# Experts' token weights spread by DMA, and order statistics moved between the experts' steps

## The edit

The product with `pick` goes. The token weights `CT` are written to DRAM once, and the queue of SyncE reads each row back 64 times, to the 64 partitions of its expert: four pairs at a time (`QUAD`), one transfer of 512 KB for each half of the partitions, two buffers per slot. VectorE's second product reads that buffer instead of PSUM.

The order statistics of layer 3's weights become a class whose steps, four per bit, are dealt into the experts' order of layer 2, one after each round in which the slots scale. They load the weights themselves before the experts begin, and leave the thresholds in `c.found`. Their counts, totals and instructions are as before; the totals use the PSUM bank that the product with `pick` had in the second slot. Layer 3 has only the perturbation left.

```diff
+class OrderStatistics:
+    BITS = tuple(range(30, -1, -1))
+    BANK = 6
...
+    def steps(self):
+        return [(n, i) for i in range(len(self.BITS)) for n in ("first", "second", "others", "keep")]
+
+    def pe(self, e, step):
+        name, i = step
+        if name == "keep":
+            e.wait_ge(self.counted, i + 1)
+            mm(self.c, self.c.ps[:, self.BANK, 0:len(self.limits)], self.c.ones[:, :], self.count[:, :]).then_inc(self.totals)
+
+    def dve(self, e, step):
+        name, i = step
+        own, found, trial, bit, count = self.c.dve_own, self.c.found, self.trial, self.bit, self.count
+        if name == "keep":
+            e.wait_ge(self.totals, i + 1)
+            e.tensor_tensor(count[:, :], self.c.ps[:, self.BANK, 0:len(self.limits)], self.limit[:, :], ALU.is_le).then_inc(own.up())
+            e.wait_ge(own.sem, own.n)
+            e.tensor_scalar(bit[:, :], count[:, :], float(1 << self.BITS[i]), None, ALU.mult).then_inc(own.up())
+            e.wait_ge(own.sem, own.n)
+            e.tensor_tensor(found[:, :], found[:, :], bit[:, :], ALU.bitwise_or).then_inc(own.up())
+            return
+        e.wait_ge(own.sem, own.n)
+        if name == "first":
+            e.tensor_scalar(trial[:, :], found[:, :], 1 << self.BITS[i], None, ALU.bitwise_or).then_inc(own.up())
+            e.wait_ge(own.sem, own.n)
+        for k in {"first": (0,), "second": (1,), "others": (2, 3)}[name]:
+            t = self.tensors[k][0]
+            for j in (2 * k, 2 * k + 1):
+                last = e.tensor_scalar(self.junk[:, 0:t.shape[1]], t[:, :], trial[:, j:j + 1].bitcast(F32), None, ALU.is_lt, ALU.add,
+                                       accum_out=count[:, j:j + 1])
...
 def l2_moe(c, ins, x, xnT):
...
-        pick = sb("pick", [E, E // 2, 2 * I])
+        QUAD, QUADS = 4, E // 2 // 4
+        spread = [[sb("spread", [P, QUAD, SEQ]) for _ in range(2)] for _ in range(2)]
...
-        c.dve.tensor_copy(pick[:, :, :].rearrange("p a (b i) -> p (a b) i", i=I), c.ident[0:E, 0:E].unsqueeze(2).to_broadcast([E, E, I]))
+        rows, rows_there = c.nc.dram_tensor("l2f_rows", [E, NT], F32).ap(), c.sem("l2f_rows")
+        c.sp.dma_start(rows, CT[:, :]).then_inc(rows_there, 16)
         c.pe.wait_ge(loaded, 64)
+        ranks = OrderStatistics(c, sb, ins)
+        ranks.load(c.sp)
+        ranks.magnitudes(c.dve)
         c.barrier()
...
-        order = [s for r in rounds([list(steps(s)) for s in range(2)], (0, 0)) for s in r]
+        order = []
+        rank_steps = iter(ranks.steps())
+        for r in rounds([list(steps(s)) for s in range(2)], (0, 0)):
+            order += r
+            if r[0][0] == "scale":
+                order += [("rank", s) for s in [next(rank_steps, None)] if s]
...
+        def sp(e):
+            e.wait_ge(rows_there, 16)
+            by_half = rows.rearrange("(p a) n -> a p n", a=2)
+            for n in range(NB // 2 * QUADS):
+                for s in range(2):
+                    b, q = s + 2 * (n // QUADS), n % QUADS
+                    if n >= 2:
+                        e.wait_ge(scaled, nth["scale", (s + 2 * ((n - 2) // QUADS), (n - 2) % QUADS * QUAD + QUAD - 1)])
+                    for a in range(2):
+                        src = by_half[a:a + 1, q * QUAD:(q + 1) * QUAD, b * SEQ:(b + 1) * SEQ].to_broadcast([I, QUAD, SEQ])
+                        e.dma_start(spread[s][n % 2][a * I:(a + 1) * I, :, :], src).then_inc(spread_there[s][n % 2], 16)
...
                     for j, wt in enumerate((wg, wu)):
-                        mm(c, c.ps[:, bk + j, :], wt[:, 2 * p:2 * p + 2, :].rearrange("p a i -> p (a i)"), xs)
-                    mm(c, c.ps[:, bk + 2, :], pick[:, p, :], CT[:, b * SEQ:(b + 1) * SEQ]).then_inc(pair_mm)
+                        i = mm(c, c.ps[:, bk + j, :], wt[:, 2 * p:2 * p + 2, :].rearrange("p a i -> p (a i)"), xs)
+                    i.then_inc(pair_mm)
...
-                    e.tensor_tensor(h[:, :], h[:, :], c.ps[:, bk + 2, :], ALU.mult).then_inc(scaled)
+                    n = b // 2 * QUADS + p // QUAD
+                    e.wait_ge(spread_there[b % 2][n % 2], 32 * (n // 2 + 1))
+                    e.tensor_tensor(h[:, :], h[:, :], spread[b % 2][n % 2][:, p % QUAD, :], ALU.mult).then_inc(scaled)
+                elif name == "rank":
+                    ranks.dve(e, it)
...
 def l3_ffn(c, ins, x, xn, xnT):
...
-            thr = order_statistics(c, pctx, [a[:, :] for a in absolute for _ in range(2)], limits)
+            thr = c.found[:, :].bitcast(F32)
```

More of the change, by code:

```diff
@@ L1710, in output_weights, with __init__, load, magnitudes @@
     return wo
+class OrderStatistics:
+    BITS = tuple(range(30, -1, -1))
+    SPARSITY = 0.1
+    BANK = 6
+    def __init__(self, c, sb, ins):
+        self.c = c
+        w = lambda n: ins["L3_ffn_" + n]
+        F = w("W1").shape[1]
+        FC = F // P
+        self.tensors = [(sb("abs", [P, F]), P * F), (sb("abs", [P, F]), P * F), (sb("abs", [P, FC]), F), (sb("abs", [P, 1]), P)]
+        self.sources = [w("W1"), w("W2").rearrange("(a p) n -> p a n", p=P), column_view(w("b1"), FC), column_view(w("b2"), 1)]
+        self.limits = []
+        for _, n in self.tensors:
+            k = max(1, int(n * self.SPARSITY / 2))
+            self.limits += [k - 1, n - k]
+        n = len(self.limits)
+        self.trial, self.bit = sb("trial", [P, n], I32), sb("bit", [P, n], I32)
+        self.count, self.limit, self.junk = sb("count", [P, n]), sb("limit", [P, n]), sb("junk", [P, F])
+        self.loaded, self.counted, self.totals = (c.sem("ranks_" + s) for s in ("loaded", "counted", "totals"))
+    def load(self, e):
+        for (t, _), src in zip(self.tensors, self.sources):
+            dst = t[:, :].rearrange("p (a n) -> p a n", n=P) if len(src.shape) == 3 else t[:, :]
+            e.dma_start(dst, src, allow_slow_non_contiguous=True).then_inc(self.loaded, 16)
+    def magnitudes(self, e):
+        own = self.c.dve_own
+        e.wait_ge(self.loaded, 16 * len(self.tensors))
+        for t, _ in self.tensors:
+            e.tensor_scalar(t[:, :].bitcast(I32), t[:, :].bitcast(I32), 0x7FFFFFFF, None, ALU.bitwise_and).then_inc(own.up())
+        for j, k in enumerate(self.limits):
+            e.memset(self.limit[:, j:j + 1], float(k)).then_inc(own.up())
+        e.memset(self.c.found[:, :].bitcast(F32), 0.0).then_inc(own.up())
+    def steps(self):
[25 more added lines that the diff above has]
+                                       accum_out=count[:, j:j + 1])
+                if j == len(self.limits) - 1:
+                    last.then_inc(self.counted)
+                else:
+                    last.then_inc(own.up())
+                    e.wait_ge(own.sem, own.n)
@@ L1867, in steps @@
             yield ended
-        order = [s for r in rounds([list(steps(s)) for s in range(2)], (0, 0)) for s in r]
+        order = []
[4 more added lines that the diff above has]
+                order += [("rank", s) for s in [next(rank_steps, None)] if s]
+        assert next(rank_steps, None) is None
         nth = ordinals(order)
         pair_mm, gated, scaled, all_down, added = (c.sem("l2f_" + n) for n in ("pair_mm", "gated", "scaled", "all_down", "added"))
+        spread_there = [[c.sem(f"l2f_spread{s}{k}") for k in range(2)] for s in range(2)]
+        def sp(e):
[9 more added lines that the diff above has]
+                        e.dma_start(spread[s][n % 2][a * I:(a + 1) * I, :, :], src).then_inc(spread_there[s][n % 2], 16)
         def pe(e):
@@ L1898, in pe @@
                     down(it, LAST).then_inc(all_down)
+                elif name == "rank":
+                    ranks.pe(e, it)
         def act(e):
@@ L1921, in dve @@
                     e.tensor_tensor(x_of(x, it), x_of(x, it), c.ps[:, slots[it % 2]["bank"] + 3, :], ALU.add).then_inc(added)
+        sp(c.sp)
         pe(c.pe)
@@ L2084, in l3_mamba @@
         c.barrier()
[L2087 to L2127, removed]
 def l3_ffn(c, ins, x, xn, xnT):
@@ L2132, in l3_ffn @@
     FC = F // P
-    PERTURB, SPARSITY = 0.8, 0.1
+    PERTURB = 0.8
     with ExitStack() as ctx:
@@ L2138, in l3_ffn @@
         w1, w2, b1, b2 = sb("w1", [P, 2, F]), sb("w2", [P, 2, F]), sb("b1", [P, 2, FC]), sb("b2", [1, 2, P])
-        b2c, wr, br, gb = sb("b2c", [P, 1]), sb("wr", [P, E]), sb("br", [1, E]), sb("gb", [P, 2])
+        wr, br, gb = sb("wr", [P, E]), sb("br", [1, E]), sb("gb", [P, 2])
         prob = sb("prob", [P, TILES, 2])
@@ L2147, in sp_load @@
             e.dma_start(b2[:, 0, :], row(w("b2"))).then_inc(loaded, 16)
-            e.dma_start(b2c[:, :], column_view(w("b2"), 1), allow_slow_non_contiguous=True).then_inc(loaded, 16)
             e.dma_start(wr[:, :], w("Wr")).then_inc(loaded, 16)
@@ L2156, in l3_ffn @@
             pb = lambda name, shape, dt=F32: c.sb(pctx, name, shape, dt)
-            tensors = [(w1[:, 0, :], w1[:, 1, :], P * F), (w2[:, 0, :], w2[:, 1, :], P * F), (b1[:, 0, :], b1[:, 1, :], F), (b2c[:, :], None, P)]
```

(16 more changed lines are left out.)

## The computation

```python
# layer 2, for each expert e; weight[t, e] is 0 where token t does not go to e
h = silu(x @ w_gate[e]) * (x @ w_up[e])
out += weight[:, e] * (h @ w_down[e])
```

```python
flat = abs(w).ravel(); n = flat.shape[0]; k = max(1, int(n * 0.1 / 2))
s = sort(flat); thr_bot = s[k - 1]; thr_top = s[n - k]
tier = where(abs(w) >= thr_top, -1.0, where(abs(w) <= thr_bot, 1.0, 0.0))
pw = w + 0.8 * w * tier          # experts 1..7 share pw, expert 0 has w
```

## Baseline

| | |
|---|---|
| time, median of 3 runs | 11209.55 us (11199.04 to 11212.17) |
| profiled execution, its own time | 11207.88 us |
| its span | 11206.6 us |
| TensorE matmul busy | 9283.9 us (83%) |
| VectorE busy | 8443.4 us (75%) |
| ScalarE busy | 4719.4 us (42%) |
| GpSimd busy | 3874.1 us (35%) |
| moved by DMA | 144.49 MB, 13 GB/s over the span |

### One profiled run, no edit

One profiled execution on the slowest core, in us unless ns is written; L12 is line 12 of the kernel. 1 busy time (PEld: TensorE's weight loads), 2 busy tenths in 40 slices (PEclk: granted clock), 3 DMA queues, 4 the chain that ended last, 5 costly groups with the idle time before them and its releaser, 6 DMA issues. The chain is left out here.

```text
span 11206.6 us, 230654 instructions
## 1 busy us (share of the span) xinstructions
PE 9283.9 (83%) x100567; PEld 6535.0 (58%) x100567; DVE 8443.4 (75%) x11447; ACT 4719.4 (42%) x8947; POOL 3874.1 (35%) x1555
## 2 busy tenths in 40 slices
PE   5664788799999999999995888888888886999746
PEld 3442223466666666666663777777777775444315
DVE  4558688777878878888784999999999997333352
ACT  4431322455555555555553444444444442111211
POOL 0000000222222222222231888888888883000000
PEclk8775877899999999999997999999999998999867
DMA  0000000111111111111110000000000001000000
GB/s 9 1 3 0 4 0 0 40 28 36 26 27 37 26 39 27 37 26 28 25 26 20 1 1 1 1 1 1 1 1 1 1 1 23 1 0 1 4 2 8
DMA packets 124289, 144.49 MB, mean 13 GB/s; under 512 B 49659, under 2 KB 73609, under 8 KB 122508
## 3 DMA queue, kind: packets, MB, share of 16 engines
q1 hardware_dynamic: 123276, 129.72, 4.7%
HBM read 33.13 MB, written 2.10 MB: 3 GB/s over the span
## 5 line engine op out<-in xcount | busy, mean ns | idle before, releaser
L1634 POOL TENSOR_TENSOR E<-K,X 128x2048 f32<-128x2048 f32 (+9 forms) x768 | 2722.5, 3574 | 668.1 <-DVE EV L1667 345.8
L1323 POOL TENSOR_TENSOR B<-raw,rot 128x512 f32<-128x512 f32 x768 | 1147.4, 1517 | 2812.6 <-DVE raw L1361 2812.6
L1618 ACT ACTIVATE E<-E 128x512 f32<-128x512 f32 (+63 forms) x4096 | 1355.0, 407 | 1682.4 <-DVE E L1658 1682.4
L1557 PE MATMUL ps<-ident,E 128*128 128x128 f32 (+15 forms) x10240 | 1377.2, 290 | 448.4 <-ACT E L1618 447.0
L1557 PEld LDWEIGHTS ps<-ident,E 128*128 128x128 f32 (+15 forms) x10240 | 1183.3, 138 | 551.0 <-ACT E L1618 508.7
L1658 DVE TENSOR_TENSOR E<-E,ps 128x2048 f32<-128x2048 f32 (+9 forms) x768 | 1316.6, 1714 | 6.5 <-POOL E L1634 6.5
L1667 DVE TENSOR_TENSOR EV<-E,ps 128x2048 f32<-128x2048 f32 (+9 forms) x768 | 1306.5, 1701 | 0.0
L1557 PE MATMUL ps<-ident,EV 128*128 128x128 f32 (+15 forms) x10240 | 1292.6, 279 | 0.0
L1557 PEld LDWEIGHTS ps<-ident,EV 128*128 128x128 f32 (+15 forms) x10240 | 1148.9, 134 | 31.5
L108 PE MATMUL ps<-qkv,xsT 128*128 128x512 f32 (+1 forms) x3072 | 1113.5, 605 | 54.2 <-ACT kT L1287 42.0
L113 PE MATMUL ps<-ident,E 128*128 128x128 f32 x4352 | 637.2, 297 | 246.9 <-DVE E L424 198.6
(11 more groups left out here) (392 smaller groups left out, 15385.3 us busy)
## 6 DMA issues: line engine op xcount, KB each, us to landing
V<-V SPq DMA_DIRECT2D x1440, 64.0 KB, 2.1
qkv<-in_L_ffn_Wqkv SPq DMA_DIRECT2D x6, 1536.0 KB
wo<-in_L_ffn_Wo SPq DMA_DIRECT2D x6, 512.0 KB
rot<-in_rotary SPq DMA_DIRECT2D x24, 128.0 KB
wo<-in_L_attn_Wo SPq DMA_DIRECT2D x128, 4.0 KB
wd<-in_L_ffn_w_down SPq DMA_DIRECT2D x2, 1024.0 KB, 16.0
out<-x SPq DMA_DIRECT2D x1, 2048.0 KB
w<-in_L_ffn_W SPq DMA_DIRECT2D x6, 341.0 KB
```

What stands on the lines that cost most here:

```text
L1323: i_ = e.tensor_tensor(sl["B"][:, j, :, o:o + 32], sl["raw"][:, j, :, i:i + 32], w["rot"][:, 2 + j, t, o:o + 32].unsqueeze(1).to_broadcast ...
L1557: i = c.pe.matmul(c.ps[0:r, sl["bank"] + bank, q:q + P], by_key(buf, nk, n)[:, k, q:q + r], c.ident[:, :], start=k0 + k == 0 and q == 0, s ...
L1618: i = e.activation(E[:, k, 0:seen(k0 + k)], E[:, k, 0:seen(k0 + k)], ACT.Exp)
L1634: e.tensor_tensor(E, keys.unsqueeze(2).to_broadcast(shape), bound.unsqueeze(1).to_broadcast(shape), ALU.subtract).then_inc(differences)
```

## Timing with the edit

The kernel now needs 4.1% less time.

The changed kernel takes 10751.08 us (median of 4 runs, 10745.24 to 10758.13); the kernel before, 11210.86 us over the 4 runs beside it. The ratio is 0.9587, 95% interval 0.9571 to 0.9602: faster by 460 us. The profiled execution took 10755.3 us with a span of 10754.1 us, 452.5 us less than the span before.

A forecast was written before the change was run, and what follows sets the result against it. The prediction took TensorE to set the pace in the experts' stage, busy 986.9 of 993 us. It summed 11209.5 - 256 - 176 + 12 + 15 = 10805 us, 8 times in 10 between 10765 and 10875.

The forecast's parts named there:

- The product that spreads the weights: Experts' stage, TensorE: removing the product with pick saves 1.0 us of 3.86 us a pair, 256 us over 256 pairs.
- The order statistics alone in the last layer: Last layer, 10792.7 to 10966.7 and the last step's tail: 176 us, all on the path, all of it goes.
- Their cost between the experts' steps: Experts' stage: 31 small products for totals stay on TensorE, some 12 us; a rank step once per two pairs.
- VectorE keeps up: Experts' stage: VectorE has 1.7 us to spare left; busy 533 us in about 740 with the order statistics.
- The transfers stay ahead: Experts' stage, DMA queue: 67.1 MB at 246 GB/s take 273 us of some 740, ahead by up to one buffer.
- The way to a slower kernel: Experts' stage: at 40 GB/s the 67.1 MB take 1678 us, the kernel 11720 us; slower overall given 0.03.
- The start: Start of the experts' stage: the store of CT and first transfers stand before the first product, about 15 us.

The follow-up runs named there:

- the spread alone: The changed kernel with the order statistics put back into the last layer, token weights still spread by DMA: 10904.75 us against 11209.25 us, ratio 0.9723.

## Review

### Why the prediction was right in direction and short by 54 us

The forecast was 10805 us, with a range from 10765 to 10875; the measured 10751 us lie 14 us under that range. Its parts, each beside what it measured:

- **The product that spreads the weights, taken as 1.0 us a pair, 256 us in all: this step failed.** It measured 1.25 us a pair (3.86 to 2.61 us from one gate product to the next), 320 us. The forecast read 1.05 us from the product's start to the next, and set the rest aside with the sentence that hand-overs cost a little in any order. They do not: the steps into the product (0.96 us) and from the down product to the next pair (0.99 us) held 0.1 us each that went with it, and the product's own 1.05 was 0.2 over its neighbours' 0.86. All this excess came from its having 64 rows among products of 128: with the product kept and filled up with zeros to 128 rows, each product of 512 columns took 0.86 us, the pair 3.47 us and the kernel 11114.75 instead of 11209.25 us. The change of rows is what costs: in another layer three products of 40 rows in a row took 2.77 us between products of 128, 0.19 over three times 0.86, and one alone 1.05, the same 0.19 over 0.86. It was legible before the change: the loads for the product with pick and for the down product behind it started together with their product, 0.76 us after the load ahead had ended, where the up product's load started 0.42 us ahead of its product.
  The Trainium skill's page "TensorEngine Tiling (Array Packing)", Key Properties, says that changing the tiling mode drains TensorE. The trace agrees in what it can show, no overlap of load and product at the two changes and 0.39 us a pair; that 64 rows among 128 are such a change of mode, and that a drain is the cause inside the engine, no run here shows. Its page "TensorE: Matmul & The Clock Gate", section on LDWEIGHTS, says that a load's time goes by columns and not by rows. The trace agrees: 0.184 us for the 64-row loads and about 0.19 for those of 128, both of 128 columns. So the excess is not a longer load.
- **The order statistics alone in the last layer, 176 us, all on the path: right.** From the magnitudes to the perturbation it was 177.0 us and is 1.0 us.
- **Their cost between the experts' steps, 12 us by one step for two pairs: misread and mis-sized.** The 12 us were an estimate for which no row was named. The code deals a step with every pair, so TensorE comes to a bit's total, the small product that sums its counts, before VectorE has finished the last of them, and waits 0.34 us. A bit cost 0.82 us, 31 bits 25 us. With a step only after every second pair, which is what the forecast had supposed, the wait was gone and a bit cost 0.23 us, 7 us in all: the 12 us fit neither schedule. That kernel took 10736.65 us; its interval overlaps the changed kernel's, and the trace tells the two apart.
- **VectorE keeps up: right but for the totals, with steps twice as often as supposed.** It was busy 295 of 346 us while the steps ran, and pairs in which it counted, but no total was due, still took 2.61 us.
- **The transfers stay ahead: right, though at 213 GB/s and not 246.** They kept VectorE waiting only for the first two buffers; with the spread alone the pairs took 2.61 us with the transfers running. The way to a slower kernel, transfers at 40 GB/s, did not come: the stage moved 93 to 95 GB/s at a DMA share of 0.43 to 0.45.
- **The start, 15 us for the store of the token weights and the first transfers ahead of the first product: near in size, wrong in what it is made of.** The figure named no row, and that it came near is in part luck. The first product came 7.9 us later, behind loads of the last layer's weights; with the spread alone it started 0.2 us after the token weights, so the store and the transfers do not stand before it. They came behind it: TensorE waited 3.2 us for the first scaled product, whose buffer was late, and its granted clock was 0.50, the 1.2 GHz level, from 9486.0 to 9492.0 and again from 9497.0 to 9502.4, which cost about 4 us more than before, an estimate from the steps between products. That makes some 15 us.

By difference the start and whatever else changed in the stage come to about 17 us: 320 less 25 less the 277 us by which the stretch from the token weights to the last addition grew shorter. So 320 + 176 - 25 - 17 gives the 452.5 us between the spans, to 2 us; as the 17 is a remainder, that this adds up proves nothing by itself. Against the forecast's 405 us, the product brought 64 us more, the totals cost 13 us more and the remainder 2 us more.

The main cause of the result, then: TensorE is the limit of the experts' stage, and a product that cost it 1.25 us in each of 256 pairs is gone (320 us; with the spread alone the kernel took 10904.75 instead of 11209.25 us), while 176 us of a serial stage went under another stage that left VectorE free, for 25 us there.

### What to carry to other kernels

Price a product by the period of the loop with and without it, not by its own row; and where one product has fewer rows than its neighbours, look whether the weight loads around it still start ahead of their products (here they did not with 64 or 40 rows among 128, while loads of 86 rows followed without a gap). If they don't, filling it up with zeros to the same rows may already be worth a good part of removing it: 95 us here, where removing it gave 304. When a serial chain is laid into another engine's schedule, count from the code how many steps fall to one period, and put a full round between a result and the instruction that waits for it.

### What the runs showed of the hardware that was not expected

A float32 product of 512 columns on 64 rows cost TensorE 1.25 us a pair between products of 128 rows, and the same product on 128 rows 0.86 us, at a granted clock of 1.00 in both. The 0.39 us between them go with the change of rows: three products of 40 rows in a row took 0.19 us over three times 0.86 from the first of them to the next product of 128 rows, one alone the same 0.19 over 0.86, and the loads of 86-row products among products of 128 followed without a gap. A product of 8 columns with 128 rows cost 0.23 us in the stream when nothing made it wait. A wait of 3.2 us at the start of the stage was followed by 5.4 us at a granted clock of 0.50, in which products of 512 columns came 1.71 us apart.
